# Graph kernel, last edge stage: order of the gate products, of the sums and of the fourth gather; Sigmoid for the gates

### What is the reference?

```python
edge_inputs = concat([x[src], x[dst], edge_features], axis=1)    # 128 + 128 + 64
h = layernorm(edge_inputs @ W1 + b1) * ln_g + ln_b
messages = (relu(h) @ W2 + b2) * sigmoid(edge_features @ gate_w + gate_b)
agg = segment_sum(messages, dst, 50000)
gi = agg @ W_ih.T + b_ih
gh = x @ W_hh.T + b_hh
r = sigmoid(i_r + h_r); z = sigmoid(i_z + h_z); n = tanh(i_n + r * h_n)
x4 = (1 - z) * n + z * x
```

### Which lines change?

In the last edge stage:

- the products with bfloat16 operands (those of the tails, and those with the nine-row bias) stand together, ahead of the float32 products into the same banks, and no longer between them; the order of the gates becomes r, n, input of n, z
- TensorE runs the sums ahead of the last transposes
- r and z come from Sigmoid with the full bias instead of Tanh of half the argument; the pass of ScalarE that added `bhh` to the n product is gone, and VectorE adds it as it multiplies by r; the factors 3, 0.5 and 4 fall away
- ScalarE computes n ahead of z and of the relu; VectorE computes `ni` ahead of `ya`
- GpSimd issues three of the four gathers first and the fourth between the two roots and the scatter

```diff
@@ GpSimd
             def s3_step(at):
-                at(0, gather_src(3, x3_table, s3["trs"]))
-                at(4, rsqrt(1, s3, 2, 1.0, 4.0 * LN_EPS))
+                at(0, gather_src(3, x3_table, s3["trs"], range(0, G - 1)))
+                at(4, rsqrt(1, s3, 2, 1.0, LN_EPS))
                 at(2, rsqrt(0, s3, 1, 1.0, LN_EPS))
+                at(0, gather_src(3, x3_table, s3["trs"], range(G - 1, G)))
                 at(4, scatter(3, out, bF, s3["x"]))
@@ ScalarE
-                act.activation(flat(gr[u]), flat(ps[u][1]), ACT.Tanh, bias=brz[:, 0:1], scale=0.5).then_inc(s3["r_tanh"].sem, 1)
-                act.wait_ge(*s3["n_mm"](g + 1))
-                act.activation(flat(ps[u][0]), flat(ps[u][0]), ACT.Identity, bias=bhh[:, 2:3]).then_inc(s3["hn"].sem, 1)
+                act.activation(flat(gr[u]), flat(ps[u][1]), ACT.Sigmoid, bias=brz_full[:, 0:1]).then_inc(s3["r_gate"].sem, 1)
...
-                act.activation(flat(ps[u][2]), flat(ps[u][2]), ACT.Tanh, bias=brz[:, 1:2], scale=0.5).then_inc(s3["z_tanh"].sem, 1)
+                act.activation(flat(ps[u][2]), flat(ps[u][2]), ACT.Sigmoid, bias=brz_full[:, 1:2]).then_inc(s3["z_gate"].sem, 1)
...
                 at(3, s3_gates)
                 at(4, x_of(1, s3, 2, 3, bF, [ps[u][3] for u in range(U)], None))
+                at(3, s3_n)
                 at(3, s3_z)
                 at(2, s3_relu)
-                at(3, s3_n)
@@ TensorE
                 for j in range(G):
-                    pe.matmul(ps[u][1][:, j, :], bC[u][:, j, :], bS[u][:, j, :], start=True, stop=False)
-                    last = pe.matmul(ps[u][1][:, j, :], tail[u][:, j, :], in_tail[u][:, tile_edges(j)], start=False, stop=True)
+                    pe.matmul(ps[u][1][:, j, :], tail[u][:, j, :], in_tail[u][:, tile_edges(j)], start=j == 0, stop=False)
+                for j in range(G):
+                    last = pe.matmul(ps[u][1][:, j, :], bC[u][:, j, :], bS[u][:, j, :], start=False, stop=j == G - 1)
...
+                pe.wait_ge(*s3d["gs_in"][u](16 * (use + 1)))
+                pe.wait_ge(*s3["y"](g + 1))
                 pe.wait_ge(*seg[3]["sums"](SUMS[3] * (g + 1)))
-                pe.wait_ge(*s3d["gs_in"][u](16 * (use + 1)))
                 x, a, gs = flat(xt3[u]), flat(sums[0][u]), gsum9[u][:, :]
-                pe.matmul(flat(ps[u][1]), wih[:, 0:D], a, start=True, stop=False)
+                for n, bank_ in enumerate((1, 2, 3)):
+                    pe.matmul(flat(ps[u][bank_]), b2ih9[:, n, :], gs, start=True, stop=False)
                 pe.matmul(flat(ps[u][1]), whh[:, 0:D], x, start=False, stop=False)
-                pe.matmul(flat(ps[u][1]), b2ih9[:, 0, :], gs, start=False, stop=True).then_inc(s3["r_mm"].sem, 1)
+                pe.matmul(flat(ps[u][1]), wih[:, 0:D], a, start=False, stop=True).then_inc(s3["r_mm"].sem, 1)
                 pe.matmul(flat(ps[u][0]), whh[:, 2 * D:3 * D], x, start=True, stop=True).then_inc(s3["n_mm"].sem, 1)
-                pe.wait_ge(*s3["y"](g + 1))
-                pe.matmul(flat(ps[u][2]), wih[:, D:2 * D], a, start=True, stop=False)
+                pe.matmul(flat(ps[u][3]), wih[:, 2 * D:3 * D], a, start=False, stop=True).then_inc(s3["in_mm"].sem, 1)
                 pe.matmul(flat(ps[u][2]), whh[:, D:2 * D], x, start=False, stop=False)
-                pe.matmul(flat(ps[u][2]), b2ih9[:, 1, :], gs, start=False, stop=True).then_inc(s3["z_mm"].sem, 1)
-                pe.matmul(flat(ps[u][3]), wih[:, 2 * D:3 * D], a, start=True, stop=False)
-                pe.matmul(flat(ps[u][3]), b2ih9[:, 2, :], gs, start=False, stop=True).then_inc(s3["in_mm"].sem, 1)
+                pe.matmul(flat(ps[u][2]), wih[:, D:2 * D], a, start=False, stop=True).then_inc(s3["z_mm"].sem, 1)
...
                 at(1, s3_trs)
                 at(1, s3_tr)
+                at(2, sum_runs(3, bE, [3], s3["relu"], s3["x"]))
                 at(3, s3_tr4)
-                at(2, sum_runs(3, bE, [3], s3["relu"], s3["x"]))
@@ VectorE
-                dve.scalar_tensor_tensor(flat(bG[u]), flat(gr[u]), 1.0, flat(ps[u][0]), ALU.add, ALU.mult).then_inc(s3["rh"].sem, 1)
+                dve.scalar_tensor_tensor(flat(bG[u]), flat(ps[u][0]), bhh[:, 2:3], flat(gr[u]), ALU.add, ALU.mult).then_inc(s3["rh"].sem, 1)
...
-                dve.scalar_tensor_tensor(flat(bD[u]), flat(ps[u][2]), 3.0, flat(xt3[u]), ALU.add, ALU.mult).then_inc(s3["ya"].sem, 1)
+                dve.scalar_tensor_tensor(flat(bD[u]), flat(ps[u][2]), 1.0, flat(xt3[u]), ALU.add, ALU.mult).then_inc(s3["ya"].sem, 1)
...
-                dve.scalar_tensor_tensor(flat(ps[u][3]), flat(bG[u]), 0.5, flat(ps[u][3]), ALU.mult, ALU.add).then_inc(s3["ni"].sem, 1)
+                dve.tensor_tensor(flat(ps[u][3]), flat(bG[u]), flat(ps[u][3]), ALU.add).then_inc(s3["ni"].sem, 1)
...
                 at(3, s3_rh)
                 at(2, s3_y)
+                at(3, s3_ni)
                 at(3, s3_ya)
-                at(3, s3_ni)
                 at(3, s3_yb)
```

More of the change, by code:

```diff
@@ L55 @@
 BN = 6
-SCALED = 27
+SCALED = 28
 SUMS = (G, 2 * G, G, G)
@@ L181, in build @@
         brz = sb("brz", [D, 3])
+        brz_full = sb("brz_full", [D, 3])
         m0 = sb("m0", [2 * NB, 2 * H1])
@@ L437, in build @@
         s3 = signals("trs tr xt xt3 h_mm st1 mv1 var1 rs1 fg y relu gcol r_mm z_mm in_mm n_mm "
-                                       "r_tanh z_tanh hn rh ni n ya yb yt tr4 st2 mv2 var2 rs2 shift x", E)
+                                       "r_gate=r_tanh z_gate=z_tanh rh ni n ya yb yt tr4 st2 mv2 var2 rs2 shift x", E)
         s3d = signals_by_buffer("x_in*16 tail_in*32 attr_in*16 gs_in*16", E)
@@ L798, in gather, with gather_src @@
                     ).then_inc(done[u].sem, 16)
-            def gather_src(k, table_, free):
+            def gather_src(k, table_, free, tiles=range(G)):
                 def stage(g, u, use):
[L803 to L807, removed]
+                    if tiles[0] == 0:
+                        apart(pool, *segd[k]["idx_in"][u](16 * (use + 1)))
+                        reuse(pool, free, g, stand=True)
+                        if k == 1:
+                            reuse(pool, s1["redirect"], g, stand=True)
+                    gather(table_, bW if k == 1 else bA, 0, segd[k]["src_in"], u, tiles)
                 return stage
@@ L1341, in s3_tr @@
                 pe.wait_ge(*s3d["tail_in"][u](32 * (use + 1)))
-                reuse(pe, s3["r_tanh"], g)
+                reuse(pe, s3["r_gate"], g)
                 for j in range(G):
-                    pe.matmul(ps[u][1][:, j, :], bC[u][:, j, :], bS[u][:, j, :], start=True, stop=False)
-                    last = pe.matmul(ps[u][1][:, j, :], tail[u][:, j, :], in_tail[u][:, tile_edges(j)], start=False, stop=True)
+                    pe.matmul(ps[u][1][:, j, :], tail[u][:, j, :], in_tail[u][:, tile_edges(j)], start=j == 0, stop=False)
+                for j in range(G):
+                    last = pe.matmul(ps[u][1][:, j, :], bC[u][:, j, :], bS[u][:, j, :], start=False, stop=j == G - 1)
                 last.then_inc(s3["tr"].sem, 1)
@@ L1495, in _ @@
             scaled(dve.tensor_tensor(brz[:, :], bih[:, :], bhh[:, :], ALU.add))
+            scaled(dve.tensor_tensor(brz_full[:, :], bih[:, :], bhh[:, :], ALU.add))
             scaled(dve.tensor_scalar(wup[:, :], wup[:, :], s_up, None, ALU.mult))
@@ L1974, in s3_rh @@
             def s3_rh(g, u, use):
-                dve.wait_ge(*s3["r_tanh"](g + 1))
-                dve.wait_ge(*s3["hn"](g + 1))
-                dve.scalar_tensor_tensor(flat(bG[u]), flat(gr[u]), 1.0, flat(ps[u][0]), ALU.add, ALU.mult).then_inc(s3["rh"].sem, 1)
+                dve.wait_ge(*s3["r_gate"](g + 1))
+                dve.wait_ge(*s3["n_mm"](g + 1))
+                dve.scalar_tensor_tensor(flat(bG[u]), flat(ps[u][0]), bhh[:, 2:3], flat(gr[u]), ALU.add, ALU.mult).then_inc(s3["rh"].sem, 1)
             def s3_ya(g, u, use):
-                dve.wait_ge(*s3["z_tanh"](g + 1))
-                dve.scalar_tensor_tensor(flat(bD[u]), flat(ps[u][2]), 3.0, flat(xt3[u]), ALU.add, ALU.mult).then_inc(s3["ya"].sem, 1)
+                dve.wait_ge(*s3["z_gate"](g + 1))
+                dve.scalar_tensor_tensor(flat(bD[u]), flat(ps[u][2]), 1.0, flat(xt3[u]), ALU.add, ALU.mult).then_inc(s3["ya"].sem, 1)
             def s3_ni(g, u, use):
```

### What did one profiled run look like?

How to read it: one execution, slowest core, us unless ns; L and a number is a source line. 1 busy time by engine, 2 the same in 40 slices (tenths; PEclk the granted TensorE clock), 3 DMA queues, 4 the chain that set the end, 5 groups by cost and what they waited for, 6 DMA issues and landing times. The chain is left out here.

```text
span 3314.3 us, 65247 instructions
## 1 busy us (share of the span) xinstructions
PE 2648.8 (80%) x13412; PEld 1820.1 (55%) x13412; DVE 2424.9 (73%) x9721; ACT 1616.8 (49%) x3588; POOL 2501.0 (75%) x3006
## 2 busy tenths in 40 slices
PE   4999999999977777777775777677765999999996
PEld 2666666666654444444445666555543666565563
DVE  6999999999976666666666999766665666666664
ACT  3788888888863333333332332234443444444443
POOL 7888888888867777777766777578885577677674
PEclk9999999999995555555557999899997999999998
DMA  4433334344335455555545777555554233333331
GB/s 104 144 143 141 138 136 142 143 143 143 140 111 151 146 148 153 147 156 153 150 129 158 198 196 198 154 144 153 153 147 113 75 85 82 85 91 86 87 93 36
DMA packets 426227, 438.92 MB, mean 132 GB/s; under 512 B 124619, under 2 KB 282304, under 8 KB 426175
## 3 DMA queue, kind: packets, MB, share of 16 engines
q1 hardware_dynamic: 379325, 354.03, 34.4%
q0 software_dynamic: 43968, 83.05, 10.0%
q10 hardware_dynamic: 2882, 1.28, 0.2%
HBM read 237.28 MB, written 208.53 MB: 135 GB/s over the span
## 5 line engine op out<-in xcount | busy, mean ns | idle before, releaser
L754 POOL TENSOR_TENSOR rstd<-vv,neg_half 128x4 f32<-128x4 f32 x539 | 562.6, 1044 | 45.0
L795 POOL DMA_INDIRECT bA<-x_table,idx x392 | 380.5, 971 | 136.1 <-issue 108.5
L1735 DVE SCALAR_TENSOR_TENSOR sums<-mask,sums,ps 128x128 f32<-128x128 bf16 x980 | 309.5, 345 | 160.1 <-PE ps L1207 144.5
L947 ACT ACTIVATE square<-ps 128x512 f32<-128x512 f32 x294 | 177.5, 604 | 412.5 <-PE ps L1234 291.9
L1233 PE MATMUL ps<-w_center,sums 128*128 128x128 f32 x392 | 154.4, 497 | 190.5 <-DVE sums L1735 190.5
L826 POOL DMA_INDIRECT out<-bF,scat x196 | 196.8, 1004 | 142.6 <-ACT bF L938 97.8
L1032 ACT COPY xt<-ps 128x512 f32<-128x512 f32 x196 | 113.8, 581 | 307.6 <-PE ps L1102 278.2
L795 POOL DMA_INDIRECT bW<-x_table,idx x196 | 190.7, 973 | 91.1 <-issue 44.6
L826 POOL DMA_INDIRECT x_table<-bW,scat x196 | 200.5, 1023 | 74.2 <-issue 58.8
L1583 DVE TENSOR_REDUCE mv<-square 128x4 f32<-128x512 f32 x294 | 197.3, 671 | 79.2 <-ACT square L947 79.2
L1233 PEld LDWEIGHTS ps<-w_center,sums 128*128 128x128 f32 x392 | 97.3, 308 | 279.0 <-issue 233.0
(11 more groups left out here) (315 smaller groups left out, 7841.8 us busy)
## 6 DMA issues: line engine op xcount, KB each, us to landing
x_table<-bF SPq DMA_DIRECT2D x196, 256.0 KB, 2.0
x_table<-bW SPq DMA_DIRECT2D x98, 264.0 KB, 2.3
bA<-in_x SPq DMA_DIRECT2D x98, 256.0 KB
x_table<-bD SPq DMA_DIRECT2D x98, 256.0 KB, 2.4
out<-bO SPq DMA_DIRECT2D x98, 256.0 KB, 2.1
mask<-goes_on_line SPq DMA_DIRECT2D x196, 128.0 KB, 3.7
bS<-same_run SPq DMA_DIRECT2D x98, 256.0 KB
bC<-x_table SPq DMA_DIRECT2D x98, 256.0 KB
```

The costliest lines, as they stand in the source:

```text
L754: pool.tensor_tensor(rstd[n][u][:, 0, :], vv[n][u][:, 0, :], neg_half[:, 0:G], ALU.pow).then_inc(s[f"rs{m}"].sem, 1)
L795: pool.indirect_dma_start(out=buf[u][:, j, :], out_offset=None, in_=table_, in_offset=bass.IndirectOffsetOnAxis(ap=idx[u][:, col + j:col + ...
L947: act.activation(flat(target[u]), flat(ps[u][source]), ACT.Square).then_inc(done.sem, 1)
L1735: dve.scalar_tensor_tensor(sums[h][u][:, j, :], mask[u][:, j, :], before, ps[u][b][:, j, :], ALU.mult, ALU.add).then_inc(s["sums"].sem, 1)
```

### What were the times without the change?

| what | value |
|---|---|
| median of three runs | 3321.51 us (3320.69 to 3324.27) |
| profiled execution, its own time | 3316.05 us |
| span of its profile | 3314.3 us |
| mean granted TensorE clock | 0.864 |
| TensorE busy | 2648.8 us (80%) |
| VectorE busy | 2424.9 us (73%) |
| ScalarE busy | 1616.8 us (49%) |
| GpSimd busy | 2501.0 us (75%) |

### What was expected?

TensorE was taken to bound the kernel before, and the chain through the relu the changed one: 9.0 plus 4.3 us make a 13.3 us step, 0.9 us off some 47 steps, about 42 us: 3280 us, range 3256 to 3306.

### What happened to the run time?

Run time went down by 1.8%.

| what | before | changed |
|---|---|---|
| median, same runs | 3322.13 us | 3258.86 us (3256.56 to 3259.69) |
| profiled execution, its own time | 3316.05 us | 3256.56 us |
| span of its profile | 3314.3 us | 3254.8 us |
| first to last reset gate (r) of ScalarE in the last stage (48 steps) | 699.5 us | 637.6 us |
| a step: median distance between two reset gates | 14.3 us | 13.3 us |

The changed kernel took 0.9816 times as long as the one before (95% interval 0.9803 to 0.9830), 63 us less. In the two profiled executions, which are 59.5 us apart, the stage's 48 steps are 61.9 us shorter; all of the gain is there. The step lengths are read from the start times of ScalarE's instruction for the reset gate (L1070 before, L1073 after).

What follows compares the result with a forecast made beforehand.

Steps and rivals of the forecast that it cites:

- TensorE bounds the stage: Last edge stage, kernel before: TensorE, busy 95.7 of 100 us, was said to set the step of 14.2 us.
- GpSimd's work (12.9 us): GpSimd, last edge stage: with the fourth gather in the wait, eight DMA issues and two roots still make about 12.9 us.
- the 1.46 us wait: GpSimd, last edge stage: it waits 1.46 us for the scaled rows before its scatter; the fourth gather was to fill that.
- Grouping the products, 1.4 us of TensorE's time a step: TensorE, last edge stage: grouping bfloat16 products was to save 0.8 us in the selection and 0.6 us in the gates.
- the prediction's own sum: TensorE alone, last edge stage: grouping and running the sums in idle time were to give a step of about 12.1 us.
- The chain of ScalarE and VectorE up to the relu gives a step of 13.3 us: Last edge stage: relu ends 9.0 us after the gates begin; sums, last transposes and hidden products, 4.3 us, follow: 13.3 us.
- the relu's end: ScalarE, last edge stage: the relu was estimated to end 9.0 us after the gates begin, and the sums must wait for it.
- 0.9 us off some 47 steps: Last edge stage: a step of 13.3 us instead of 14.2 was to save about 42 us in all.
- The granted clock of 0.97: TensorE, last edge stage, kernel before: it was put at 0.97 of full clock, with no gain forecast from it.
- Sigmoid and Tanh in one table set: ScalarE, last edge stage: no table loads expected; otherwise two of 1.3 us each, time near 3400 us; slower had chance 0.11.

### Why was the prediction right about the direction and short on the size?

The prediction said 3280 us (3256 to 3306), 42 us faster; measured were 3258.9 us, 63 us faster. The main cause of the gain is that a step of the last edge stage takes 13.3 us instead of 14.2. A loop on GpSimd of 14.2 us set it before: the inverse square root of the closing layer norm, the wait for ScalarE to scale the rows with it, four scatters of these rows, four gathers, and the next root. With the change that loop became shorter, because the fourth gather moved into the wait for the scaled rows, and the next limit, a chain of ScalarE and VectorE up to the relu, had been shortened as well. The second cause is that TensorE's clock, which fell to half 12 times in mid-stage, stayed full there. With the fourth gather alone put back ahead of the roots the changed kernel took 3331 us, 1.0036 times the kernel before: nothing of the gain was left.

- **"TensorE bounds the stage" was wrong for the kernel before.** It was busy 95.7 of 100 us, but with only its bfloat16 products put together in the kernel before (some 1.4 us less of its work in each step) the time went up by 0.56%, and its mean wait from 0.76 to 2.15 us. The bound was GpSimd's loop, 14.21 us from root to root in the trace; it came back as 14.24 us when the fourth gather was put back. The prediction added up GpSimd's work (12.9 us) and called the 1.46 us wait something to be filled; the wait is part of the loop, and 12.9 and 1.46 us are just about the step.
- **Grouping the products, 1.4 us of TensorE's time a step:** the saving was there (gates 6.59 to 6.0 us, selection 2.28 to about 1.5), and was worth nothing, as the prediction's own sum had it: TensorE alone was to take 12.1 us a step (its terms add up to 12.0) and another chain 13.3. With the tail products back between the others the step was 13.30 us all the same; with the bias products back it was 13.12 to 13.21, a little shorter, as the r product then comes earlier.
- **The chain of ScalarE and VectorE up to the relu gives a step of 13.3 us: right**, 13.30 measured. The sums, which wait for the relu, began 9.1 us after the gates where 9.0 had been estimated for the relu's end. With the bias pass and Tanh back the step was 13.93 us; with the last transposes ahead of the sums again it was 13.8. GpSimd lies close behind: its own work, put at 12.9 us, comes to about 13.0 (an estimate: 13.30 less 0.27 us of waiting beyond the usual gap).
- **"0.9 us off some 47 steps" left out the clock.** This is the step that missed. The granted clock of 0.97, which the prediction took as given, was 12 falls to half, each costing about 1.7 us in its step (15.8 us against 14.1). With only the sums moved ahead of the last transposes in the kernel before, the mean step was 14.09 us with no fall left, and 23 us were gained (676.4 us for 48 steps instead of 699.5). 61.9 us for the stage is then 39 us for the steps (676.4 less 637.6 us for 48 of them) and 23 us for the clock: the steps gave nearly the 42 us that had been forecast for them, and the clock the rest.
- **Sigmoid and Tanh in one table set: right.** The changed kernel loads a table once at its first Sigmoid, 1.28 us, and none in the steps after it:

```profile
L1073 ACT ACT_TABLE_LOAD x1 | 1.3, 1283 | 0.0
```

The Trainium skill, "ScalarE: Activation LUTs", section "Table sets: the hidden batching unit", lists tanh in the set of sigmoid, and the trace agrees with it.

Not settled: how the gain is shared among the parts. No run moved the fourth gather alone in the kernel before. With the gather moved but the bias pass and Tanh in place the step was still 13.93 us, so alone it could hardly have taken more than 0.3 us off a step of 14.2 (an estimate). The order of the gates, of n ahead of z and of `ni` ahead of `ya` was not put back in any run either.

Not settled either: what exactly makes the clock fall. All 12 falls in mid-stage of the kernel before begin 0.2 to 0.7 us behind the end of a wait of TensorE. But with a mean wait of 0.76 us ahead of the last transposes there were 12 falls in the kernel before, and none with 0.95 us ahead of the sums in the changed kernel; with mean waits of 1.64, 1.58 and 1.65 us there were 3 (last transposes first), 6 (Tanh back) and 17 (gathers first), and 17 with 2.15 us (only the products together). The length of one wait does not order these by itself. The Trainium skill, "TensorE: Matmul & The Clock Gate", section "What's actually happening", says that a monitor sets the clock to one of two levels by how busy TensorE has been. The records here agree on the two levels, with 1.0 and 0.5 as the only values; they do not show what the monitor looks at.

### What carries over to other kernels?

An engine that is busy 70% of the time can set the step: follow its program around once, from one instruction to the same one in the next step, and count the waits for other engines that stand inside the loop. Work that needs nothing from that wait belongs in it. A mean granted clock a little under full is worth opening: it may be whole stretches at half clock behind a wait, and a change that only moves a wait can win or lose them.

### What did the runs show of the hardware?

- TensorE's clock fell to half 12 times in a stage in which the engine was busy 95% of the time; in the fall shown above the sums behind the wait took 1.91 instead of 1.06 us. With all four gathers put back first it settled into a longer fall in every second step, which took 17.46 us against 13.25 us of the others.
- A bfloat16 product between float32 ones cost an estimated 0.35 us at width 128 (four pairs took 2.28 us, the float32 ones 0.22 us each); four together took 0.39 us in all.
- A VectorE operation with a per-partition scalar operand from SBUF and a PSUM input took 0.75 us where the one with the constant 1.0 took 0.69 us, both 128x512.
